# Inverse norms of queries and keys: a maximum and a power on POOL in place of Newton steps on DVE

### What is the reference?

```python
def l2norm(t):
    return t / jnp.maximum(jnp.linalg.norm(t, axis=-1, keepdims=True), 1e-12)

def attn_layer(x, Wqkv, qs, ksc, Wo):      # 16 heads of 64, 128 tokens, window 32
    ...
    q = l2norm(q) * qs
    k = l2norm(k) * ksc
    q = q * cos * scale + rotate_half(q) * sin * scale
    k = k * cos * inv + rotate_half(k) * sin * inv
    out = local_attention(q, k, v)
    return out.transpose(0, 2, 1, 3).reshape(b, n, INNER) @ Wo

def ffn_layer(x, g, bln, W1, b1, W2, b2):
    xn = (x - mu) / jnp.sqrt(var + 1e-05) * g + bln
    a, gate = jnp.split(xn @ W1 + b1, 2, -1)
    return a * jax.nn.gelu(gate, approximate=False) @ W2 + b2
```

### What was edited?

DVE's function of the inverse norms is taken out. POOL gets one with the same name: a maximum with 1e-24 into a new tile `floored`, and one power of -0.5 on 128x32, after POOL's sum of the rotated keys and before its bias sum of mid. The sums of squares now wait until the previous unit's `rn` has been written.

```diff
@@ -346,7 +344,7 @@
         xsT = sb("xsT", [D, T])
         ss = sb("ss", [T, 2, NH])
         rn = sb("rn", [T, 2, 2, NH])
-        rh = sb("rh", [T, 2, NH])
+        floored = sb("floored", [T, 2, NH])
         mx = sb("mx", [T, NH])
         nm = sb("nm", [T, NH])
         psums = sb("psums", [T, NH])
@@ -367,7 +365,7 @@
             "kTo0", "qT0", "qTo0", "k1", "ko1", "ksq1", "ks1", "kss1", "kc1", "kadd1", "q1", "qo1", "qsq1", "qs1", "qss1", "qc1", "qadd1", "kn1",
             "v1", "vo1", "kT1", "kTo1", "qT1", "qTo1", "newt", "S01", "S23", "e0", "pm0", "p0", "e1", "pm1", "p1", "e2", "pm2", "p2", "e3", "pm3",
             "p3", "O0", "O1", "oT0", "oT1", "y0", "y1", "x1", "sh", "xab", "norm", "root", "xn", "xnT", "xnTo", "hg", "ha", "gelu", "gate", "zx",
-            "zT", "z", "x", "neg0", "neg1", "neg2", "neg3", "PT",)}
+            "zT", "z", "x", "floor", "neg0", "neg1", "neg2", "neg3", "PT",)}
         tables_made = sem("tables_made")
         dve_own = steps("dve_own_step", ["done"])
 
@@ -687,6 +685,16 @@
                 pool.wait_ge(done["xn"], n)
                 pool.tensor_tensor(mv[:, 3:4], mv[:, 2:3], half[:], ALU.pow).then_inc(done["root"], 1)
 
+            def norms_inverted(n):
+
+                for name in ("kss0", "kss1", "qss0", "qss1"):
+                    pool.wait_ge(done[name], n + 1)
+                pool.wait_ge(done["newt"], n)
+                pool.tensor_scalar(floored[:], ss[:], 1e-24, None, ALU.max).then_inc(done["floor"], 1)
+                pool.wait_ge(done["floor"], n + 1)
+                pool.wait_ge(done["e3"], max(n - 1, 0))
+                pool.tensor_tensor(rn[:, n % 2], floored[:], half[:].unsqueeze(2).to_broadcast([T, 2, NH]), ALU.pow).then_inc(done["newt"], 1)
+
             for h in range(UNITS + 2):
                 new, mid, old = h, h - 1, h - 2
                 if 0 <= mid < UNITS:
@@ -701,6 +709,7 @@
                     keys_cosine(new, 1)
                     keys_cosine(new, 0)
                     keys_rotated(new, 0)
+                    norms_inverted(new)
                 if 0 <= mid < UNITS:
                     attended_kept(mid)
                 if new < UNITS:
@@ -1542,32 +1551,14 @@
             def keys_summed(n, j):
 
                 dve.wait_ge(done[f"ksq{j}"], n + 1)
+                dve.wait_ge(done["newt"], n)
                 dve.tensor_reduce(ss[:, 1, 8 * j:8 * j + 8], by_head(sq[:, 1, eight(j)]), AX.X, ALU.add).then_inc(done[f"kss{j}"], 1)
 
             def queries_summed(n, j):
 
                 dve.wait_ge(done[f"qsq{j}"], n + 1)
+                dve.wait_ge(done["newt"], n)
                 dve.tensor_reduce(ss[:, 0, 8 * j:8 * j + 8], by_head(sq[:, 0, eight(j)]), AX.X, ALU.add).then_inc(done[f"qss{j}"], 1)
-
-            def norms_inverted(n):
-
-                for name in ("kss0", "kss1", "qss0", "qss1"):
-                    dve.wait_ge(done[name], n + 1)
-                dve.tensor_scalar(ss[:], ss[:], 1e-24, None, ALU.max).then_inc(dve_own.sem, dve_own.step("done"))
-                dve.wait_ge(dve_own.sem, dve_own.turn)
-                dve.wait_ge(done["e3"], max(n - 1, 0))
-                y = rn[:, n % 2]
-                dve.tensor_scalar(y.bitcast(I32), ss[:].bitcast(I32), -0.5, RSQRT_MAGIC, ALU.mult, ALU.add).then_inc(dve_own.sem, dve_own.step("done"))
-                for i in range(RSQRT_STEPS):
-                    dve.wait_ge(dve_own.sem, dve_own.turn)
-                    dve.tensor_tensor(rh[:], y, y, ALU.mult).then_inc(dve_own.sem, dve_own.step("done"))
-                    dve.wait_ge(dve_own.sem, dve_own.turn)
-                    dve.scalar_tensor_tensor(rh[:], rh[:], -0.5, ss[:], ALU.mult, ALU.mult).then_inc(dve_own.sem, dve_own.step("done"))
-                    dve.wait_ge(dve_own.sem, dve_own.turn)
-                    ins = dve.scalar_tensor_tensor(y, rh[:], 1.5, y, ALU.add, ALU.mult)
-                    if i < RSQRT_STEPS - 1:
-                        ins.then_inc(dve_own.sem, dve_own.step("done"))
-                ins.then_inc(done["newt"], 1)
 
             def attended(n):
 
@@ -1969,7 +1960,6 @@
                     keys_summed(new, 0)
                     queries_summed(new, 0)
                     keys_sine(new, 0)
-                    norms_inverted(new)
                 if 0 <= mid < UNITS:
                     attended(mid)
                 if new < UNITS:
```

More of the change, by code:

```diff
@@ L98 @@
 C_AT, C_ALL = offsets(("b1", 4), ("bq", 1), ("mb1", 4 * NE), ("m0", 1), ("m1", 1), ("-m0", 1), ("-m1", 1), ("off", 1), ("nz", 1), ("z", 1))
-RSQRT_MAGIC = float(0x5F3759DF)
-RSQRT_STEPS = 3
 SETUP = [
```

### What does the profiler show before the change?

One profiled execution on the slowest core, in us unless ns is written; L12 is line 12 of the kernel. 1 busy time (PEld: TensorE's weight loads), 2 busy tenths in 40 slices (PEclk: granted clock), 3 DMA queues, 4 the chain that ended last, 5 costly groups with the idle time before them and its releaser, 6 DMA issues.

```text
span 575.1 us, 9352 instructions; the slowest of 8 cores (573.1 to 575.1 us)
## 1 busy us (share of the span) xinstructions
PE 381.1 (66%) x3044; PEld 268.5 (47%) x3044; DVE 414.1 (72%) x970; ACT 275.2 (48%) x743; POOL 243.2 (42%) x213
## 2 busy tenths in 40 slices
PE   0200485257895663878778787879787879796855
PEld 0100451145792431465546464647474647473644
DVE  0799884633214749798989888888989888989842
ACT  0221310024342211657585858485858485858572
POOL 0634311420400217474747473737373737464600
PEclk9999999986797756879897979897989897989887
DMA  6995000000000000000041004000400050000000
GB/s 153 326 329 183 2 1 0 0 1 1 2 0 0 1 0 0 2 1 1 2 137 52 2 2 156 34 2 0 166 24 2 2 186 5 0 2 2 1 2 9
DMA packets 3587, 25.70 MB, mean 45 GB/s; under 512 B 747, under 2 KB 1876, under 8 KB 2388
## 3 DMA queue, kind: packets, MB, share of 16 engines
q1 hardware_dynamic: 3540, 25.11, 13.4%
HBM read 24.98 MB, written 0.13 MB: 44 GB/s over the span
## 4 chain that ended last, share of the span: by engine, by line
DVE 27%; issue 24%; PE 20%; POOL 9%; ACT 1%; DVEq 0%; POOLq 0%; ACTq 0%
DVE arena L1519 5%; DVE arena L1462 3%; DVE arena L1540 3%; DVE ss L1550 3%; PE pC L818 3%; DVE ss L1545 3%; DVE mx L1498 2%; POOL arena L634 2%; POOL arena L640 2%; PE pD L996 2%; PE pC L935 2%; PE pA L964 2%; DVE arena L1509 1%; PE pC L945 1%; PE pB L973 1%
## 5 line engine op out<-in xcount | busy, mean ns | idle before, releaser
L648 POOL TENSOR_TENSOR arena<-arena,RT 128x512 f32<-128x512 f32 x24 | 37.9, 1580 | 58.6 <-issue 53.3
L1026 PE MATMUL pB<-ident_sb,arena 128*128 128x128 f32 x96 | 24.7, 407 | 43.9 <-DVE arena L1533 43.9
L1230 ACT ACTIVATE arena<-pB,nm,rn 128x128 f32<-128x128 f32 x96 | 42.4, 462 | 14.0 <-DVE nm L1502 14.0
L1533 DVE TENSOR_TENSOR arena<-arena,rsum 128x512 f32<-128x512 f32 x48 | 45.9, 956 | 1.6
L165 POOL TENSOR_TENSOR N<-N,minus_half 128x1 f32<-128x1 f32 x14 | 7.7, 549 | 85.4 <-DVE N L158 61.5
L1026 PEld LDWEIGHTS pB<-ident_sb,arena 128*128 128x128 f32 x96 | 15.8, 201 | 57.3 <-DVE arena L1533 57.3
L1230 ACT ACTIVATE arena<-pA,nm,rn 128x128 f32<-128x128 f32 x96 | 42.5, 472 | 0.0
L1462 DVE TENSOR_TENSOR arena<-arena,RT 128x256 f32<-128x256 f32 x48 | 42.4, 922 | 0.0
L1198 ACT COPY arena<-pC 128x512 f32<-128x512 f32 x24 | 14.1, 585 | 48.0 <-PE pC L1103 32.3
L880 PE MATMUL pC<-arena 128*16 128x8 f32 x256 | 7.0, 174 | 43.1 <-DVE arena L1602 43.1
L634 POOL TENSOR_TENSOR arena<-arena 128x512 f32<-128x512 f32 x24 | 30.7, 1279 | 6.7 <-DVE arena L1462 5.9
(11 more groups left out here) (327 smaller groups left out, 1192.0 us busy)
## 6 DMA issues: line engine op xcount, KB each, us to landing
WL<-w_l SPq DMA_DIRECT2D x6, 2624.0 KB, 11.5
arena<-mw SPq DMA_DIRECT2D x2, 2048.0 KB, 17.2
W<-w SPq DMA_DIRECT2D x1, 1540.0 KB
R<-r SPq DMA_DIRECT2D x1, 906.5 KB
RT<-scales SPq DMA_DIRECT2D x1, 768.0 KB
W<-w SPq DMA_DIRECT2D x1, 398.0 KB
B<-l_b SPq DMA_DIRECT2D x1, 384.0 KB
X<-x SPq DMA_DIRECT2D x1, 128.0 KB, 2.6
```

The costliest lines, as they stand in the source:

```text
L648: pool.tensor_tensor(by_head(rc[:, 0, eight(j)]), by_head(qk[:, 0, eight(j)]), RT[:, unit(n)[1], 0, :].unsqueeze(1).to_broadcast([T, NH // ...
L1026: ins = pe.transpose(group(g)[:, 128 * i:128 * i + 128], prob[:, 4 * g + i, :], ident[:])
L1230: ins = act.activation(prob[:, 4 * g + i, :], group(g)[:, 128 * i:128 * i + 128], ACT.Exp, bias=nm[:, h:h + 1], scale=rn[:, n % 2, 0, h:h ...
L1533: dve.tensor_tensor(prob[:, 4 * g:4 * g + 4, :], prob[:, 4 * g:4 * g + 4, :], rsum[:, in_group(g)].unsqueeze(2).to_broadcast([T, 4, T]), A ...
```

### How long did it take before?

| | before |
|---|---|
| median time of 3 runs | 577.21 us (577.2 to 577.92) |
| span of the profiled execution, slowest core | 575.1 us (cores 573.1 to 575.1) |
| mean granted TensorE clock, both dies | 0.882 of full speed |
| DVE busy | 414.1 us (72%) |
| PE busy | 381.1 us (66%) |
| ACT busy | 275.2 us (48%) |
| POOL busy | 243.2 us (42%) |
| chain that ended last | DVE 27%, issue 24%, PE 20%, POOL 9% |

### Faster or slower?

The kernel now needs 11.0% more time.

| | before | after |
|---|---|---|
| median time | 577.29 us (577.2 to 577.92, 4 runs) | 641.39 us (639.17 to 643.14, 4 runs) |
| span of the profiled execution, slowest core | 575.1 us | 641.3 us |
| mean granted TensorE clock of that core | 0.882 | 0.825 |
| DVE busy | 414.1 us | 376.3 us |
| POOL busy | 243.2 us | 305.0 us |

The ratio of the times is 1.110, with a 95% interval of 1.108 to 1.113: the kernel became 64.1 us slower. DVE does 37.8 us less and POOL 61.8 us more. TensorE, which has exactly the same 3044 products in both, is busy for 34 us longer; that is a first hint of a second cost.

A forecast was written before the change was run, and what follows sets the result against it. The prediction took POOL's queue ahead of the root of the variance as the bound: 2.85 us against 2.15 us idle, 0.7 us a turn, 8.4 us in twelve, on 577.2 us gives 586 us; range 569 to 622 us.

The forecast's parts named there:

- What bounds the turn: End of each turn: DVE's norms delay the attention output's addition about 0.6 us, some 7 us in twelve; POOL idles 2.15 us.
- the forecast for a power that fits in the idle time: POOL's power under 30 ns a column, addition 0.6 us earlier each turn, about 570 us; 36% for faster by over 0.2%.
- The price of a column: POOL's power on 128x32: 60 ns for each further column likeliest, 0.55 + 31 x 0.06 = 2.4 us.
- the prediction's 0.45 us for the maximum and the handovers: POOL's queue each turn: 0.45 us beside the power's 2.4 us, 2.85 us together against 2.15 us idle.
- its own bound: POOL's power on 128x32: about 8 us if each of the 32 columns costs some 0.25 us without overlap.
- The path: End of each turn: POOL's root of the variance, which the next feed-forward starts from, comes 0.7 us later, 8.4 us in twelve.
- DVE's freed time: DVE, each turn: some 3.3 us of small instructions removed, and the freed time becomes a wait for POOL.

### Why was the prediction wrong?

The main cause: the power of -0.5 on 128x32 takes POOL 5.44 us, against 0.24 us for a subtraction on the same operands (with which the kernel took 564.8 us), and it stands in POOL's in-order queue ahead of two results that other engines wait for, the root of the variance (DVE) and the keys times their norms (TensorE). The kernel went from 577.3 us to 641.4 us. With the power added to the kernel before, its result read by nobody and the Newton steps kept, the kernel took 639.0 us.

- **What bounds the turn: right, its size small.** The prediction had DVE's norms delay the attention sum by 0.6 us a turn, some 7 us in all, and POOL with 2.15 us of idle time before it. With a subtraction in the power's place the kernel fell by 11.8 us, 1 us a turn; the forecast for a power that fits in the idle time was about 570 us, and the kernel took 564.8 us.
- **The price of a column: the first step that failed.** The prediction took 60 ns a column and 2.4 us for the power, between bounds of 1 and 8 us. The column takes (5.44 - 0.55)/31 = 0.158 us. With the prediction's 0.45 us for the maximum and the handovers that is 5.9 us against 2.15 us of idle time, so by its own sum the root comes 3.7 us late in each turn and not 0.7 us, and the time is 577.2 + 12 x 3.74 = 622 us, the very end of its range. The range did not even hold its own bound: a power of 8 us gives 653 us by the same sum. The row of one column at 549 ns, with an estimated start-up of 0.3 us, said about 250 ns a column if the columns don't overlap; two thirds of that was true, and the prediction had bet on much more overlap without a row for it. The Trainium skill ("GPSIMD Engine Reference", section 3.1) puts an ordinary two-input operation at about 2.6 cycles an element, an estimate of 0.07 us for 32 elements. That fits inside the 0.24 us that the whole subtraction took; the power took 5.44 us, so the figure does not carry over to it.
- **TensorE's clock: the second step that failed, a term left out.** The prediction charged only the delay of the root. In the changed kernel TensorE stands idle for 49.5 us in twelve turns, waiting for the keys' product, and 5.3 us of it in one turn in the middle; its granted clock there is then 0.50 (1.2 GHz) for 5.6 us, where it had been 1.00 (2.4 GHz), and the transposes and the feed-forward take 7.1 us in place of 4.9 us. With three useless products in that wait, the power untouched, the kernel took 617.4 us: the clock is about 24 of the 64.1 us, the queue some 40 us. The Trainium skill ("TensorE: Matmul & The Clock Gate", section "What's actually happening") says that "the default state is throttled, and activity releases the throttle"; the products that did nothing but keep the clock up agree with it.
- **The path: right, but half of it.** The prediction named the root of the variance as what the next feed-forward waits for. With the root taken ahead of the power the kernel took 679.4 us, since TensorE's queue has the keys' transposes ahead of the feed-forward's, and the power began later. Both results are held up by the power.
- **DVE's freed time: as foreseen.** DVE did 37.8 us less work and waited 43.7 us for the root.

The range ended at 622 us. The queue alone, 617.4 us as measured with the clock held up, would have been inside; the clock took the time out of it.

### What carries over to other kernels?

Before an operation is moved to an engine with idle time, its cost there has to be known at the width it will have. Where only a time at width one is known, the sum has to be worked out for columns that don't overlap too, and the range has to hold that result: here 8 us was the bound, and 5.44 us the truth. Then look at what stands behind it in that engine's queue: the same power cut in two, with only the keys' half ahead of the results that others wait for, gave 586.7 us in place of 641.4 us. And a wait that lands on TensorE can cost more than itself: here it was some 4 us a turn, the products behind it ran at the lower clock, and that was about a third of the loss.

### What did the runs show of the hardware?

- POOL's power in float costs 0.158 us for each further column of 128 partitions, in a straight line: 0.55 us for 1 column, 2.91 us for 16, 5.44 us for 32. At 32 columns a subtraction takes 0.24 us.
- The long power on POOL did not slow DVE's small products. In the kernel with both the power and the Newton steps, DVE's 128x32 product took 1.14 us beside POOL's sum of 128x512, and 0.19 us beside the power.
- Work that nobody reads made the kernel faster: three 128x512 products a turn, 2.7 us of TensorE's time, took about 24 us off the total, with the granted clock at 1.00 behind them in place of 0.50.
